# Woven edge stages of a graph network kernel: another order of work on each engine, edge work in finer pieces

## The edit

In both stages TensorE's node projection goes from last to first in the half step. On VectorE, filter and product (layer 1) and scan, differ, subtract and select (layer 2) stand between mix and sample. Two long operations are split: layer 1's product gives up its normalization part as `measure`, with own buffers by parity; layer 2's measure gives up its moments as `sample`, and apply its masking as `mask_rows`. Waits that were joint are separate: the transposes of gathered rows wait for one gather and not for two, and loads have semaphores of their own.

```diff
 edge_layer1, sync
                 def load(c, j, s):
                     if not first(j):
-                        sp.wait_ge(measured, c + 1 - NS)
+                        sp.wait_ge(got[s], 64 * j)
+                        sp.wait_ge(got_src[s], 64 * j)
                     sp.dma_start(ix[:, s, :], iv[:, c, :]).then_inc(filled[s], 16)
-                    sp.dma_start(fl[:, s, :], fv[:, c, :]).then_inc(filled[s], 16)
-                    sp.dma_start(ea[:, s, :, :], rows4(D["edges"], c)[:, :, 0:F]).then_inc(filled[s], 16)
+                def load_edges(c, j, s):      # waits turned_e, c + 1 - NS; loads ea
+                def load_factors(c, j, s):    # waits multiplied, c + 1 - NS; loads fl
-                blend(Steps(sp, own), nodes, 2, (0, nf.load(sp)), (12, store, True), (0, load, True),
-                      (2, load_ranks, True), (7, nf.store(sp)))
+                blend(Steps(sp, own), nodes, 2, (0, nf.load(sp)), (0, load, True), (0, load_edges, True),
+                      (2, load_factors, True), (2, load_ranks, True), (7, nf.store(sp)), (10, store, True))
 edge_layer1, gpsimd
                 def gather(c, j, s):
-                    pool.wait_ge(filled[s], 48 * (j + 1))
+                    pool.wait_ge(filled[s], 16 * (j + 1))
+                    if not first(j):
+                        pool.wait_ge(turned, c + 1 - NS)
+                        pool.wait_ge(measured, c + 1 - NS)
                 def gather_src(c, j, s):
-                    gather4(pool, mr[:, s, :, F:2 * F], D["x1"], ix[:, s, :], IX_SRC_D, got[s])
+                    gather4(pool, mr[:, s, :, F:2 * F], D["x1"], ix[:, s, :], IX_SRC_D, got_src[s])
                 def send(c, j, s):
                     pool.wait_ge(multiplied, c + 1)
-                    pool.wait_ge(got[s], 128 * (j + 1))
+                    pool.wait_ge(got_src[s], 64 * (j + 1))
-                blend(Steps(pool, own), nodes, 2, (0, gather, True), (6, send, True), (0, gather_src, True))
+                blend(Steps(pool, own), nodes, 2, (0, gather, True), (7, send, True), (0, gather_src, True))
 edge_layer1, vector
                     v.sem_inc(multiplied, 1)
-                    v.scalar_tensor_tensor(out=vv[:, :, :], in0=xd[:, s, :, :], scalar=2.0,
+
+                def measure(c, j, s):
+                    v.wait_ge(got[s], 64 * (j + 1))
+                    v.scalar_tensor_tensor(out=vv[:, s % 2, :, :], in0=xd[:, s, :, :], scalar=2.0,
                                                   in1=spread(env.h0), op0=ALU.mult, op1=ALU.add).then_inc(own_v, one(st))
...
-                blend(st, nodes, 2, (3, nf.invert(v)), (3, nf.mix(v)), (2, copy, True), (4, nf.invert2(v)),
-                      (4, nf.mask(v)), (4, filt, True), (4, nf.offset(v)), (3, nf.sample2(v)), (6, finish, True),
-                      (5, product, True), (3, nf.weigh2(v)), (2, nf.sample(v)), (2, nf.weigh1(v)))
+                blend(st, nodes, 2, (3, nf.invert(v)), (3, nf.mix(v)), (4, filt, True), (6, product, True),
+                      (2, nf.sample(v)), (2, nf.weigh1(v)), (3, nf.sample2(v)), (1, copy, True), (3, measure, True),
+                      (4, nf.invert2(v)), (4, nf.mask(v)), (6, finish, True), (4, nf.offset(v)), (3, nf.weigh2(v)))
 edge_layer1, scalar
-                blend(st, nodes, 2, (3, nf.root(act)), (1, copy, True), (1, nf.relu(act)), (4, nf.root2(act)),
-                      (6, root, True), (0, nf.copy(act)), (3, soft, True), (5, nf.norm(act)))
+                blend(st, nodes, 2, (5, nf.norm(act)), (4, nf.root2(act)), (3, soft, True), (1, nf.relu(act)),
+                      (0, nf.copy(act)), (0, copy, True), (4, root, True), (2, nf.root(act)))
 edge_layer1, tensor
                 def turn(c, j, s):
-                    pe.wait_ge(got[s], 128 * (j + 1))
+                    pe.wait_ge(got[s], 64 * (j + 1))
-                blend(Steps(pe, own), nodes, 2, (1, nf.hide(pe)), (0, nf.turn(pe)), (2, hide, True), (6, nf.gram(pe)),
-                      (4, project, True), (0, turn, True), (1, turn_edges, True), (2, nf.project(pe)))
+                blend(Steps(pe, own), nodes, 2, (2, nf.project(pe)), (1, nf.hide(pe)), (0, nf.turn(pe)),
+                      (5, project, True), (0, turn, True), (1, turn_edges, True), (2, hide, True), (6, nf.gram(pe)))
 edge_layer2, vector
+                def sample(c, j, s):
                     v.wait_ge(copied_x, c + 1)
+                    v.wait_ge(added, c + 1)
                     moments(v, st, vv[:, s], stats, mv[:, s])
...
-                blend(st, nodes, 2, (3, nf.invert(v)), (3, nf.mix(v)), (2, scan, True), (3, subtract, True),
-                      (4, nf.invert2(v)), (3, select, True), (4, nf.mask(v)), (0, differ, True), (4, nf.offset(v)),
-                      (3, nf.sample2(v)), (4, measure, True), (5, scale, True), (3, nf.weigh2(v)), (2, nf.sample(v)),
-                      (2, nf.weigh1(v)))
+                blend(st, nodes, 2, (3, nf.invert(v)), (3, nf.mix(v)), (2, scan, True), (0, differ, True),
+                      (3, subtract, True), (3, select, True), (2, nf.sample(v)), (2, nf.weigh1(v)), (3, nf.sample2(v)),
+                      (4, measure, True), (5, sample, True), (4, nf.invert2(v)), (4, nf.mask(v)), (7, scale, True),
+                      (4, nf.offset(v)), (3, nf.weigh2(v)))
 edge_layer2, scalar
+                def mask_rows(c, j, s):
+                    act.wait_ge(normed, c + 1)
+                    if not first(j):
+                        act.wait_ge(grammed, c + 1 - NS)
                     for g in range(G):
                         last = act.activation(xg[:, s, g, 0:F], xu[:, s, g, :], ACT.Copy, scale=once[:, s, g:g + 1])
-                    last.then_inc(normed, 1)
+                    last.then_inc(masked, 1)
...
-                blend(st, nodes, 2, (3, nf.root(act)), (1, copy, True), (5, root, True), (1, nf.relu(act)),
-                      (2, bias, True), (4, nf.root2(act)), (0, nf.copy(act)), (6, apply, True), (5, nf.norm(act)))
+                blend(st, nodes, 2, (5, nf.norm(act)), (4, nf.root2(act)), (1, copy, True), (8, apply, True),
+                      (9, mask_rows, True), (1, nf.relu(act)), (0, nf.copy(act)), (2, bias, True), (6, root, True),
+                      (2, nf.root(act)))
 edge_layer2, tensor
-                blend(Steps(pe, own), nodes, 2, (1, nf.hide(pe)), (0, nf.turn(pe)), (3, back, True), (7, gram, True),
-                      (6, nf.gram(pe)), (0, turn, True), (1, mix, True), (2, nf.project(pe)))
+                blend(Steps(pe, own), nodes, 2, (2, nf.project(pe)), (1, nf.hide(pe)), (0, nf.turn(pe)),
+                      (6, nf.gram(pe)), (10, gram, True), (3, back, True), (1, mix, True), (0, turn, True))
```

More of the change, by code:

```diff
@@ L1077, in edge_layer1 @@
         xt, et, sp_t, sp_r, fs = m.sb("xt", NS, W), m.sb("et", NS, W), m.sb("sp_t", W), m.sb("sp_r", W), m.sb("fs", NS, W)
-        fr = m.sb("fr", G, F)
-        vv, stats, mv, sd, xo = m.sb("vv", G, F), m.sb("stats", G, 6), m.sb("mv", G, 2), m.sb("sd", G), m.sb("xo", NS, G, F)
+        fr, spare = m.sb("fr", G, F), m.sb("spare", 1)
+        vv, stats, mv, sd, xo = m.sb("vv", 2, G, F), m.sb("stats", G, 6), m.sb("mv", 2, G, 2), m.sb("sd", 2, G), m.sb("xo", NS, G, F)
         tde, pe1, pf, px = (m.ps(n) for n in ("tde", "pe1", "pf", "px"))
-        (filled, ranks_in, got, stored, sent, turned, turned_e, copied_x, copied_e, hidden, softened, filtered, projected, multiplied,
+        (filled, edges_in, factors_in, ranks_in, got, got_src, stored, sent, turned, turned_e, copied_x, copied_e, hidden, softened, filtered, projected, multiplied,
          measured, rooted, normed, own_v, own_a, own) = m.sems(
-            "filled* ranks_in* got* stored* sent* turned turned_e copied_x copied_e hidden softened filtered projected multiplied "
+            "filled* edges_in* factors_in* ranks_in* got* got_src* stored* sent* turned turned_e copied_x copied_e hidden softened filtered projected multiplied "
             "measured rooted normed own_v own_a own")
@@ L1091, in load @@
                     if not first(j):
-                        sp.wait_ge(measured, c + 1 - NS)
+                        sp.wait_ge(got[s], 64 * j)
+                        sp.wait_ge(got_src[s], 64 * j)
                     sp.sem_inc(own, 1)
                     sp.dma_start(ix[:, s, :], iv[:, c, :]).then_inc(filled[s], 16)
-                    sp.dma_start(fl[:, s, :], fv[:, c, :]).then_inc(filled[s], 16)
-                    sp.dma_start(ea[:, s, :, :], rows4(D["edges"], c)[:, :, 0:F]).then_inc(filled[s], 16)
+                def load_edges(c, j, s):
+                    if not first(j):
+                        sp.wait_ge(turned_e, c + 1 - NS)
+                    sp.sem_inc(own, 1)
+                    sp.dma_start(ea[:, s, :, :], rows4(D["edges"], c)[:, :, 0:F]).then_inc(edges_in[s], 16)
+                def load_factors(c, j, s):
+                    if not first(j):
+                        sp.wait_ge(multiplied, c + 1 - NS)
```

(50 more changed lines are left out.)

## The program it belongs to

```python
def layer1(node, edge, src, dst):
    f = ssp(edge @ We1 + be1) @ We2 + be2          # ssp: softplus - log 2
    msg = (node @ Wn)[dst] * f
    agg = segment_sum(msg, src, N)
    return node + ssp(agg @ W2 + b2) @ W3 + b3

def layer2(x, src, dst):
    feat = concatenate([x[dst], x[src] - x[dst]], -1)
    out = segment_max(feat @ W.T + b, dst, N)
    return where(isfinite(out), out, 0.0)
x = layernorm(x + layer0(x)); x = layernorm(x + layer1(x)); x = layernorm(x + layer2(x)); ...
```

## Baseline

| | |
|---|---|
| Time, median of 3 runs | 5231.03 us (5223.38 to 5231.71) |
| The profiled execution | 5229.2 us, span 5227.3 us, granted TensorE clock 0.83 |
| TensorE busy | 3763.9 us (72%) |
| VectorE busy | 3083.4 us (59%) |
| ScalarE busy | 2578.3 us (49%) |
| GpSimd busy | 1611.3 us (31%) |

### One profiled run, no edit

How to read it: one execution, slowest core, us unless ns; L and a number is a source line. 1 busy time by engine, 2 the same in 40 slices (tenths; PEclk the granted TensorE clock), 3 DMA queues, 4 the chain that set the end, 5 groups by cost and what they waited for, 6 DMA issues and landing times. The chain is left out here.

```text
span 5227.3 us, 68616 instructions
## 1 busy us (share of the span) xinstructions
PE 3763.9 (72%) x13248; PEld 2176.1 (42%) x13248; DVE 3083.4 (59%) x10103; ACT 2578.3 (49%) x4786; POOL 1611.3 (31%) x1614
## 2 busy tenths in 40 slices
PE   6776266466654466665786998987998988997762
PEld 1222144354542245554443554433444433444652
DVE  6998466456565566565343444774455774335874
ACT  0233134456556645444553444554555553666873
POOL 0477466355440132221644000430000430002437
PEclk8788687787786588787998999998999998997555
DMA  0333234343334423332975554877555875445863
GB/s 25 103 104 103 44 99 112 87 120 114 112 100 130 117 74 92 88 91 80 250 216 176 183 183 165 274 228 209 189 204 188 271 231 166 153 153 187 275 226 114
DMA packets 711507, 788.78 MB, mean 151 GB/s; under 512 B 180390, under 2 KB 415110, under 8 KB 711220
## 3 DMA queue, kind: packets, MB, share of 16 engines
q1 hardware_dynamic: 654518, 684.04, 43.3%
q0 software_dynamic: 49600, 89.68, 6.1%
q10 hardware_dynamic: 7200, 13.11, 0.7%
HBM read 475.95 MB, written 313.99 MB: 151 GB/s over the span
## 5 line engine op out<-in xcount | busy, mean ns | idle before, releaser
L860 POOL DMA_INDIRECT gs_hs<-scratch_hr,gs_ix x200 | 210.3, 1051 | 1264.5 <-DMA gs_ix<-scratch_index 1218.8
L2468 DVE COPY pbn_z<-pbn_p 128x512 f32<-128x512 f32 (+1 forms) x294 | 202.8, 690 | 627.2 <-PE pbn_p L2437 627.0
L2437 PE MATMUL pbn_p<-pbn_y,l_w 128*128 128x512 f32 x1176 | 550.9, 591 | 0.0
L2388 ACT ACTIVATE pbn_y<-pbn_p,norm 128x512 f32<-128x512 f32 (+1 forms) x588 | 423.3, 769 | 180.2 <-PE pbn_p L2428 180.1
L2075 PE MATMUL gs_p<-gs_h,l_w1e 128*128 128x512 f32 (+1 forms) x784 | 365.7, 610 | 56.0 <-ACT gs_h L2087 30.6
L2428 PE MATMUL pbn_p<-pbn_h,l_w1e 128*128 128x512 f32 (+1 forms) x784 | 370.5, 596 | 19.7 <-ACT pbn_h L2373 19.7
L2437 PEld LDWEIGHTS pbn_p<-pbn_y,l_w 128*128 128x128 f32 x1176 | 223.1, 190 | 279.0 <-issue 270.5
L2574 POOL TENSOR_TENSOR rn_x<-rn_x,bias_rows 128x512 f32<-128x512 f32 x98 | 124.5, 1270 | 642.7 <-DMA rn_x<-scratch_x 642.5
L2117 DVE BATCH_NORM_STATS2 node_stats<-gs_p 128x512 f32 (+1 forms) x392 | 247.3, 681 | 110.9 <-PE gs_p L2075 110.9
L860 POOL DMA_INDIRECT e_xs<-scratch_x,e_ix x100 | 94.6, 946 | 614.0 <-DMA e_keep<-scratch_keep_d 588.7
L1717 ACT ACTIVATE f_sd<-f_mv,eps 128x4 f32<-128x4 f32 x98 | 29.2, 298 | 509.8 <-DVE f_mv L1763 509.5
(11 more groups left out here) (439 smaller groups left out, 9641.7 us busy)
## 6 DMA issues: line engine op xcount, KB each, us to landing
scratch_zb<-pbn_z SPq DMA_DIRECT2D x194, 256.0 KB
scratch_hr<-pbn_r SPq DMA_DIRECT2D x194, 256.0 KB, 2.5
scratch_x<-e_xo SPq DMA_DIRECT2D x100, 256.0 KB, 3.3
f_x<-in_x SPq DMA_DIRECT2D x97, 256.0 KB
scratch_x<-f_x SPq DMA_DIRECT2D x97, 256.0 KB
pbn_x<-scratch_x SPq DMA_DIRECT2D x97, 256.0 KB
gs_zn<-scratch_zb SPq DMA_DIRECT2D x97, 256.0 KB, 4.6
pbn_z<-scratch_zb SPq DMA_DIRECT2D x97, 256.0 KB
```

What stands on the lines that cost most here:

```text
L860: pool.indirect_dma_start(out=out[:, g, :], out_offset=None, in_=table, in_offset=bass.IndirectOffsetOnAxis(ap=ix[:, g * NIX + k:g * NIX + ...
L2388: act.activation(y[:, s, k, 0:n], p1[s % 2][k][:, 0:n], ACT.Relu, scale=norm1[:, 0, k:k + 1], bias=norm1[:, 1, k:k + 1]).then_inc(own_a, o ...
L2437: last = pe.matmul(p2[s % 2][:, 0:n], env.w2[:, i, k, :], y[:, s, k, 0:n], start=k == 0, stop=k == 1)
L2468: v.tensor_copy(z2[:, s, 0:n], p2[s % 2][:, 0:n]).then_inc(written, 1)
```

## Measured

Run time went down by 4.0%.

The kernel after takes 5020.18 us (median of 4 runs, 5012.0 to 5022.95) against 5231.34 us: the ratio is 0.9597, with a 95% interval of 0.9581 to 0.9614. The profiled execution has a span of 5021.2 us, 206.1 us less than before.

What follows compares the result with a forecast made beforehand. Both stages were taken as bound by waits in a ring, not by an engine; savings of 95 and 130 us, 225 in all, less some for TensorE's lower clock, made 210, hence 5020 us, 4945 to 5110 in 8 of 10 cases.

Steps and rivals of the forecast that it cites:

- 95 us for the first stage: First stage: forecast saving of 25 x 3.8 us, two half steps going from 23.3 to 19.5 us.
- 130 us for the second: Second stage: forecast saving of 24 x 5.4 us, two half steps going from 26.9 to 21.5 us.
- some 15 us for a lower TensorE clock: Both stages: some gain lost to TensorE's lower clock (0.78 and 0.79), taking the saving from 225 to 210 us.
- select alone: Second stage before: the transpose back waits 4.70 us for VectorE's select, and the node projection stands behind it.
- opening the rings: Both stages: taking the projection out from behind gather and select waits, with edge work filling VectorE's wait; 225 us in all.
- the ring over GpSimd: First stage before: send at 1203.12 us, source gather from 1208.22, its landing frees transposes, then projection, read at 1219.31.
- 19.5 us per two half steps: First stage after: 14 us of VectorE work plus short dependency waits and waits for the projection in odd half steps.
- let VectorE set the pace: Both stages after: VectorE's nearly unchanged work, 14 and 17 us per two half steps, becomes the bound.
- this wait beside ScalarE's softplus: First stage, odd half steps: VectorE still waits for the projection while ScalarE does the long softplus; within the 19.5 us.
- The 21.5 us for after: Second stage after: forecast time of two half steps, from 17 us of VectorE work plus waits; 26.9 us before.
- GpSimd's twelve transfers: First stage: at about 1.28 us each they take 15.3 us and stay below the new pace.
- The way to slower: Late gathers hold TensorE and the node root: first stage 25 us, second wins nothing, 5275 us; slower 0.07.

## Afterwards

### Why the prediction was right, and where it missed

The prediction said 5020 us, and the kernel takes 5020.18 us. That the two agree so closely is luck: two terms erred in opposite directions. The prediction had 95 us for the first stage (node work woven with layer 1's edges) and 130 us for the second (with layer 2's), less some 15 us for a lower TensorE clock. Measured were 47.6 and 159.0 us, 206.6 instead of 210.

**The main cause.** In the second stage the node projection on TensorE stood behind transposes that wait for VectorE's differ and select. These are TensorE's waits in 350 us of that stage of the kernel before (us in total, times, longest); L1457 belongs to differ, L1484 to select:

```profile
PE e_ta L867 <- DVEq L1457: 71.2, 13, 7.6
PE e_tr L1574 <- DVEq L1484: 60.5, 13, 5.0
```

Taken out from behind them, together with the new orders and pieces of ScalarE and VectorE, the projection lets two half steps (the time of one edge chunk) go from 25.46 to 18.83 us, 159 of the 206 us. With TensorE's order alone put back in the changed kernel they took 29.61 us, longer than before, and VectorE waited 140 us of 350 for the projection. With TensorE's order and one moved operation on ScalarE, and all else as before, they took 21.37 us: 4.1 of the 6.6 us. How the other 2.5 us divide between VectorE's order, ScalarE's and the finer pieces was not tried. The prediction had this mechanism right, though it named select alone.

**It needs its partner.** The prediction credited the projection's new place on TensorE with opening the rings (the loops of waits from engine to engine), and gave ScalarE's new order no part in it. With TensorE's new order alone the kernel took 5407.45 us, slower than before by 176: ScalarE's relu then waits for the node product that TensorE makes behind the projection, the node's second root stands behind relu, and VectorE waited 134.1 us of 350 for that root. With the second root also moved ahead of relu it took 5174.32 us. The ring that was opened at TensorE had closed at ScalarE, whose order still followed the old meeting point.

**The step that failed: the ring over GpSimd in the first stage.** The prediction had the first stage bound by send, source gather, transposes and the projection behind them, and read the gather's landing as what frees the transposes. The trace of the kernel before does not bear that out: in 350 us TensorE stood idle for that gather for 1.2 us (last row below). With the transposes parted from the source gather and nothing else, two half steps fell from 22.65 to 22.27 us. With the projection back in its old place and all else changed they took 20.32 us, as good as the whole change (20.66). What held the first stage was, as far as the runs show, TensorE's edge work waiting for VectorE's work of the same half step. TensorE's waits of the kernel before, in 350 us of the first stage, had it:

```profile
PE e_pe L1233 <- DVE e_et L1147: 123.9, 15, 11.3
...
PE e_tde L867 <- DMA e_mr<-scratch_x,e_ix: 1.2, 3, 0.5
```

TensorE's edge product waits 123.9 us in 15 pairs of half steps for the copy that VectorE makes in the same half step; the edge projection, and behind all of it the node projection, follow. With six edge pieces merely moved to other half steps, and every order left, that wait was gone and two half steps took 21.05 us: 38 of the 48 us. Which of the six did it was not tried. The chain over the source gather came second: in that run TensorE waited 69.2 us of 350 for it.

**The size of the first stage's gain.** 19.5 us per two half steps were forecast, 20.66 measured, and the count of reads in a window had put the kernel before at 23.3 us instead of 22.65: 3.8 us of gain became 2.0. The forecast let VectorE set the pace; it is busy for 63 of 100 us there, and its waits of the kernel after, in 350 us, show the rest:

```profile
DVE f_stats L1783 <- PE f_po L1712: 61.8, 32, 3.4
DVE e_et L1161 <- PE e_tde L867: 22.4, 16, 1.9
DVE f_sd L1801 <- issue: 17.4, 4, 5.8
```

Every half step still waits about 1.9 us for the projection; in the odd ones nothing stands between mix and the read. VectorE's copy waits 1.4 us per two half steps for TensorE's transposes, and where its loop starts again VectorE pauses (last row). The wait for the projection can be filled. With measure (VectorE's normalization part of the edge work) put between mix and the read the kernel took 4980.11 us, 40 less than the kernel after, and two half steps took 19.35 us. The prediction named this wait beside ScalarE's softplus; ScalarE's time in the softplus is no part of it, for without its exponential and logarithm two half steps still took 20.70 us, and the wait was 63.3 us.

**The size of the second stage's gain.** Forecast were 5.4 us per two half steps, measured 6.6. The count in a window had given 26.9 us for the kernel before, where the edge operation's first and last start give 25.46. The 21.5 us for after held 17 us of VectorE's work and 4.5 us of waits; VectorE is busy for 81 of 100 us there, so about 15.3 of 18.83 us, and idle for 3.5 us.

**The clock.** The prediction took off some 15 us for the lower TensorE clock. The granted clock went from 0.78 to 0.82 and from 0.79 to 0.88 in 100 us of each stage. But the projection itself, now the first work after a pause, runs at the lower level in the even half steps of the first stage. These windows of the kernel after hold one projection each, the first after 4.40 us without TensorE work, the second after 1.68 us (length, then busy time by engine; the third number from the end is the granted clock):

```profile
1228.60:1232.30 3.70, 3.54 (x16) 3.57 (x17) 2.07 (x6) 0.40 (x2) 0.41 (x1) 0.50 0.53 144
1238.40:1240.50 2.10, 2.06 (x17) 2.08 (x18) 0.00 (x1) 2.08 (x5) 1.79 (x2) 1.00 0.29 85
```

0.50 is the level of 1.2 GHz and 1.00 that of 2.4 GHz; the projection takes about 3.7 us in the one and 2.1 us in the other. The Trainium skill, "TensorE: Matmul & The Clock Gate", section "What's actually happening", says that the clock has these two levels and falls back when the engine has been idle; the trace agrees. That this costs the first stage some 1.6 us per two half steps is an estimate from these two windows; no run isolates it, or the 15 us of the sum.

**GpSimd and the way to slower.** GpSimd's twelve transfers of the first stage, put at 15.3 us, stay below the pace, as forecast: in the kernel after twelve in a row took 15.4 us (1210.17 to 1225.61 us) of 20.66. The way to slower, late gathers that hold up TensorE, did not come: in the first stage's waits of the kernel after none of TensorE's is for a gather.

### What to carry to other kernels

When engines run fixed lists and meet through semaphores, look for each place where an engine waits for work of its own half step, and try one more half step between the two: six edge pieces moved in this way, with every order left, gave 38 us here. Moving an operation forward on one engine moves the meeting point on every engine behind it, so follow its result through all the lists before you move it (5407 us alone, 5174 us with one root moved along). And a chain that you can trace is only proved to be the bound when it is opened alone: the one over GpSimd gave 0.4 us of 2.0, and the idle time that its landing ended, 1.2 us of 350, had said so.

### What the runs showed of the hardware

VectorE pauses where its loop starts again, and waits there for nothing that the profile shows. In the first stage of the kernel after such a pause of 5.7 to 5.8 us comes three times, 88 to 89 us apart, that is, once per turn of four edge chunks, and as often as this loop of four turns starts again. In the second stage, whose loop has the same number of half steps in each of its three turns, it comes twice and is 2.7 us long (VectorE's waits in 300 us: us in total, times, longest):

```profile
DVE f_sd L1801 <- issue: 5.4, 2, 2.7
```

That the start of the loop is the cause is read from this spacing alone, and what makes the difference between the two stages was not tried.

A change of ScalarE's function table costs its load, here 1.28 us, and nothing more that shows. The timeline of ScalarE in the kernel after:

```profile
1217.06 0.67 ACT L1063 ACTIVATE e_sp_t<-e_pe,vcol 128x512 f32<-128x512 f32 x1
...
1217.75 1.28 ACT L1065 ACT_TABLE_LOAD   x1
...
1219.04 0.63 ACT L1065 ACTIVATE e_sp_t<-e_sp_t 128x512 f32<-128x512 f32 x1
```

The load begins 0.02 us after the operation ahead of it ends, takes 1.28 us, and the next operation begins 0.01 us later. The Trainium skill, "ScalarE: Activation LUTs", section "What ACT_TABLE_LOAD costs", gives about 1283 ns for the load, which the trace bears out, and about 1380 ns more for a drain; of that the trace shows nothing here, and the measurement decides.
